# Feed-forward hidden values quantised once per tile of 704 columns instead of twice per 352

## What was changed

The seven quantising steps work on a whole tile (704 columns, two halves) once both halves are gated; their times lie beside the gate and up steps of the next tile. H1, H2 and HV get room of their own, HB is doubled, and the gating of the next half no longer waits for the quantisation of the last. GpSimd's scales, rounding and parts are once per tile too. Transposes, copies, down product and add move one unit later, and a feed-forward part is one unit longer in the table. The room set aside for software DMA is cut to 4096 bytes. The number of tiles, the products and the transposes are as before.

```diff
-GATE_AT, UP_AT, TANH_AT, HT_AT, HTC_AT = -0.75, -0.55, -0.42, 1.7, 1.8
-DOWN_AT, ADD_AT = {False: 2.05, True: 2.45}, {False: 2.6, True: 3.2}
+GATE_AT, UP_AT, TANH_AT = -0.75, -0.55, -0.42
+TILE_SCALE_AT, TILE_POOL_AT, HT_AT, HTC_AT = 0.65, 1.5, (2.45, 2.75), (2.55, 2.85)
+DOWN_AT, ADD_AT = {False: 3.05, True: 3.4}, {False: 3.6, True: 4.1}
+TILE_STEPS_AT = (0.3, 0.48, 0.56, 0.64, 0.84, 1.25, 1.4)
+PAIR_STEPS_AT = (0.0, 0.16, 0.24, 0.34, 0.54, 0.68, 0.8)
...
     for k in range(n):
         ev += [(at[k] + GATE_AT, "gate", k), (at[k] + UP_AT, "up", k), (at[k] + TANH_AT, "tanh", k), (at[k], "h", k),
-               (at[k] + 0.65, "hscale", k), (at[k] + 0.85, "hpool", k),
-               (at[k] + HT_AT, "ht", k), (at[k] + HTC_AT, "htcopy", k)]
+               (at[k // 2 * 2 + 1] + HT_AT[k % 2], "ht", k), (at[k // 2 * 2 + 1] + HTC_AT[k % 2], "htcopy", k)]
         if k % 2:
-            ev += [(at[k] + DOWN_AT[alone], "down", k // 2), (at[k] + ADD_AT[alone], "add", k // 2)]
-    return sorted(ev), t + 1.7
+            ev += [(at[k], "tile", k // 2), (at[k] + TILE_SCALE_AT, "tilescale", k // 2),
+                   (at[k] + TILE_POOL_AT, "tilepool", k // 2),
+                   (at[k] + DOWN_AT[alone], "down", k // 2), (at[k] + ADD_AT[alone], "add", k // 2)]
+    return sorted(ev), t + 2.7
...
-        BMH = sb("BMH", [P, 2, 4, HH // BLK])
+        BMH = sb("BMH", [P, 2, 4, HID // BLK])
         BMXT = sb("BMXT", [P, 2, 32], BF16)
-        BMHT = sb("BMHT", [P, 2, HH // BLK], BF16)
+        BMHT = sb("BMHT", [P, 2, HID // BLK], BF16)
+        HX = sb("HX", [P, 2, HID])
+        HV = sb("HV", [P, HID], F16)
...
-        HB = SC[:, 4800:4800 + HH]
-        H1 = SC[:, 5152:5152 + HH]
-        H2 = SC[:, 5504:5504 + HH]
-        HV = SC[:, 5856:5856 + 176].bitcast(F16)
...
-                    elif kind == "hscale":
+                    elif kind == "tilescale":
                         yield t0 + k * t
                         pool.wait_ge(hmax_ready, i + 1)
                         if i >= 2:
                             pool.wait_ge(hq_parts, 2 * i - 2)
                         scale_parts(BMH[:, i % 2, :, :], BMHT[:, i % 2, :], hscale_ready, 3 * i)
-                    elif kind == "hpool":
+                    elif kind == "tilepool":
                         yield t0 + k * t
                         pool.wait_ge(hq_ready, i + 1)
                         if i >= 1:
                             pool.wait_ge(hq_parts, 2 * i)
-                        po.tensor_tensor(HV, H1, H2, ALU.subtract).then_inc(h_rounded, 1)
+                        po.tensor_tensor(HV[:, :], H1, H2, ALU.subtract).then_inc(h_rounded, 1)
                         pool.wait_ge(h_rounded, i + 1)
-                        if i >= 2:
-                            pool.wait_ge(ht_psum, i - 1)
+                        if i >= 1:
+                            pool.wait_ge(ht_psum, 2 * i)
                         pool.wait_ge(hscale_ready, 3 * i + 3)
                         for j, scale in enumerate((BMHT[:, i % 2, :], BMH[:, i % 2, 3, :])):
-                            po.tensor_tensor(blocks(HQ[:, i % 2, j, 0:HH]), blocks(HV),
-                                             spread(scale, HH // BLK), ALU.mult).then_inc(hq_parts, 1)
+                            out = HQ[:, :, j, 0:HH].rearrange("p h (b j) -> p h b j", j=BLK)
+                            po.tensor_tensor(out, HV[:, :].rearrange("p (h b j) -> p h b j", h=2, j=BLK),
+                                             scale.rearrange("p (h b) -> p h b", h=2).unsqueeze(3)
+                                             .broadcast_to([P, 2, HH // BLK, BLK]), ALU.mult).then_inc(hq_parts, 1)
...
-                        pe.wait_ge(hq_parts, 2 * (i + 1))
+                        pe.wait_ge(hq_parts, 2 * (i // 2 + 1))
...
-            def quantise(src, t1, t2, bm, nb, floor, max_ready, number, done, t0, dt):
-                go, wait = chain[0].go, chain[0].wait
-                yield t0
+            def quantise(src, t1, t2, bm, nb, floor, max_ready, number, done, times, scaled=None):
+                mine = [0]
+                def go(ins):
+                    chain[0].go(ins)
+                    mine[0] = chain[0].n
+                def wait():
+                    dve.wait_ge(vec_chain, mine[0])
+                yield times[0]
                 ve.tensor_reduce(bm[:, 0, :], blocks(src), AX.X, ALU.max,
                                  apply_absolute_value=True).then_inc(max_ready, 1)
-                yield t0 + 0.16 * dt
+                yield times[1]
                 dve.wait_ge(max_ready, number)
                 go(ve.scalar_tensor_tensor(bm[:, 2, :], bm[:, 0, :], SIXTH_DOWN,
                                            FLOOR[:, floor:floor + 1].broadcast_to([P, nb]), ALU.mult, ALU.max))
-                yield t0 + 0.24 * dt
+                yield times[2]
                 wait()
                 go(ve.reciprocal(bm[:, 2, :], bm[:, 2, :]))
-                yield t0 + 0.34 * dt
+                yield times[3]
                 wait()
                 go(ve.tensor_tensor(blocks(t1), blocks(src), spread(bm[:, 2, :], nb), ALU.mult))
-                yield t0 + 0.54 * dt
+                if scaled is not None:
+                    scaled.append(mine[0])
+                yield times[4]
                 wait()
                 go(ve.tensor_scalar(t2.bitcast(I32), t1.bitcast(I32), EXPONENT, None, ALU.bitwise_and))
-                yield t0 + 0.68 * dt
+                yield times[5]
                 wait()
                 go(ve.tensor_scalar(t2, t2, 1.0, MAGIC, ALU.max, ALU.mult))
-                yield t0 + 0.8 * dt
+                yield times[6]
                 wait()
                 ve.tensor_tensor(t1, t1, t2, ALU.add).then_inc(done, 1)
...
+                scaled = []
+                def rows(t):
+                    if xb is XV:
+                        yield t0 + k * t
+                        dve.wait_ge(o_added, NT)
+                    yield from moments(xb, t0 + k * t, 1.0 * k, X_UP)
+                def pair(t, i):
+                    cols = slice(512 * i, 512 * i + 512)
+                    yield t0 + k * t
+                    dve.wait_ge(xn_ready, 2 * i + 2)
+                    if i >= 1:
+                        dve.wait_ge(x_rounded, i)
+                    if i >= 2:
+                        dve.wait_ge(xq_parts, 2 * i - 2)
+                    yield from quantise(XNF[:, cols], Q1, Q2, BMX[:, i % 2, :, :], 32, 1, xmax_ready, i + 1, xq_ready,
+                                        [t0 + k * (t + 0.9 * at) for at in PAIR_STEPS_AT])
+                def half(t, i):
+                    yield t0 + k * t
+                    dve.wait_ge(tanh_ready, i + 1)
+                    if i >= 1:
+                        dve.wait_ge(h_ready, i)
+                    ve.scalar_tensor_tensor(HA, TH, 1.0, B5[:, 0:HH], ALU.add, ALU.mult).then_inc(gated, 1)
+                    yield t0 + k * (t + 0.15)
+                    dve.wait_ge(gated, i + 1)
+                    dve.wait_ge(up_psum, i + 1)
+                    if i >= 2:
+                        dve.wait_ge(vec_chain, scaled[i // 2 - 1])
+                    ve.scalar_tensor_tensor(HB[:, i % 2 * HH:i % 2 * HH + HH], HA, 0.5 * DOWN * DOWN * X_UP, B6[:, 0:HH],
+                                            ALU.mult, ALU.mult).then_inc(h_ready, 1)
+                def tile(t, i):
+                    yield t0 + k * (t + TILE_STEPS_AT[0])
+                    dve.wait_ge(h_ready, 2 * i + 2)
+                    if i >= 2:
+                        dve.wait_ge(hq_parts, 2 * i - 2)
+                    if i >= 1:
+                        dve.wait_ge(h_rounded, i)
+                    yield from quantise(HB, H1, H2, BMH[:, i % 2, :, :], HID // BLK, 1, hmax_ready, i + 1, hq_ready,
+                                        [t0 + k * (t + at) for at in TILE_STEPS_AT], scaled)
+                programs = []
                 for t, kind, i in ff_times(tiles, first, alone)[0]:
                     if kind == "moments":
-                        if xb is XV:
-                            dve.wait_ge(o_added, NT)
-                        yield from moments(xb, t0 + k * t, 1.0 * k, X_UP)
+                        programs.append(rows(t))
                     elif kind == "pair":
-                        cols = slice(512 * i, 512 * i + 512)
-                        yield t0 + k * t
-                        dve.wait_ge(xn_ready, 2 * i + 2)
-                        if i >= 1:
-                            dve.wait_ge(x_rounded, i)
-                        if i >= 2:
-                            dve.wait_ge(xq_parts, 2 * i - 2)
-                        yield from quantise(XNF[:, cols], Q1, Q2, BMX[:, i % 2, :, :], 32, 1, xmax_ready, i + 1, xq_ready,
-                                            t0 + k * t, 0.9 * k)
+                        programs.append(pair(t, i))
                     elif kind == "h":
-                        yield t0 + k * t
```

(31 more changed lines are left out.)

## What the kernel has to compute

```python
def fp4_quant_dequant(x):            # blocks of 16 along the last dim
    xb = x.reshape(shape[:-1] + (shape[-1] // 16, 16))
    scale = jnp.maximum(jnp.max(jnp.abs(xb), axis=-1, keepdims=True) / 6.0, 1e-12)
    xn = xb / scale
    idx = jnp.searchsorted(_MID, jnp.abs(xn))
    return (_GRID[idx] * jnp.sign(xn) * scale).reshape(shape)

def fp4_linear(x, w):
    return jnp.einsum('bsk,nk->bsn', fp4_quant_dequant(x), fp4_quant_dequant(w))

gate = fp4_linear(x, w_gate)         # 256 -> 704
y = fp4_linear(x, w_up)              # 256 -> 704
h = jax.nn.silu(gate) * y
return fp4_linear(h, w_down)         # 704 -> 256

x = x + attn_a(layernorm(x)); x = x + ffn(layernorm(x))
x = x + attn_b(layernorm(x)); x = x + ffn(layernorm(x))
```

## Where the time went without the edit

| | before |
|---|---|
| median of 3 runs, us | 4364.67 (4353.39 to 4369.86) |
| the profiled execution, us | 4363.09 |
| its span, us | 4361.1 |
| TensorE busy, us | 3328.3 (76%) |
| VectorE busy, us | 2758.4 (63%) |
| GpSimd busy, us | 1743.2 (40%) |
| ScalarE busy, us | 1540.1 (35%) |
| mean granted TensorE clock | 0.876 |

### Profiler output for the unedited kernel

One profiled execution on the slowest core, in us unless ns is written; L12 is line 12 of the kernel. 1 busy time (PEld: TensorE's weight loads), 2 busy tenths in 40 slices (PEclk: granted clock), 3 DMA queues, 4 the chain that ended last, 5 costly groups with the idle time before them and its releaser, 6 DMA issues.

```text
span 4361.1 us, 59083 instructions
## 1 busy us (share of the span) xinstructions
PE 3328.3 (76%) x21180; PEld 1749.9 (40%) x21180; DVE 2758.4 (63%) x6518; ACT 1540.1 (35%) x3108; POOL 1743.2 (40%) x2542
## 2 busy tenths in 40 slices
PE   5558887778768877688777887678887778778876
PEld 3323443444434434354343444344443444434324
DVE  6844584956759465674657747486584856749437
ACT  2214333333324333233333333333333333333342
POOL 2621262633526143351544515354262633526216
PEclk7779898899879988799888988889898898979988
DMA  1022101121020210202102110112101121020200
GB/s 61 1 62 65 37 4 44 27 66 37 3 70 1 66 37 3 71 13 56 36 14 59 56 30 20 38 34 66 37 3 37 34 66 37 3 70 1 72 23 10
DMA packets 96893, 160.48 MB, mean 37 GB/s; under 512 B 13904, under 2 KB 33232, under 8 KB 95568
## 3 DMA queue, kind: packets, MB, share of 16 engines
q1 hardware_dynamic: 94704, 155.76, 14.0%
q10 hardware_dynamic: 1888, 0.84, 0.1%
HBM read 81.05 MB, written 58.72 MB: 32 GB/s over the span
## 4 chain that ended last, share of the span: by engine, by line
PE 34%; DVE 27%; POOL 14%; issue 12%; ACT 6%; DMA 5%; SPq 1%; POOLq 0%; ACTq 0%; DVEq 0%; another core or an unknown queue 0%
DVE NM L1480 8%; POOL HQ L756 4%; PE PS L1003 3%; PE PS L814 3%; PE PS L849 3%; DMA BIG<-content_parts_d 3%; PE PS L850 3%; PE PS L1138 3%; PE PS L1076 2%; POOL SC L750 2%; PE PS L944 2%; DVE ST L1386 2%; PE PS L1135 2%; PE PS L878 2%; POOL SC L706 1%
## 5 line engine op out<-in xcount | busy, mean ns | idle before, releaser
L1214 ACT ACTIVATE BIG<-PS 128x512 f32<-128x512 f32 (+3 forms) x1536 | 704.4, 489 | 1013.9 <-PE PS L850 1010.8
L1480 DVE TENSOR_REDUCE NM<-PS 128x1 f32<-128x512 f32 (+3 forms) x1536 | 799.0, 546 | 119.4 <-PE PS L835 87.2
L832 PE MATMUL PS<-BIG 128*128 128x512 f16 (+3 forms) x1536 | 485.8, 350 | 307.8 <-DVE NM L1480 228.6
L849 PE MATMUL PS<-BIG 128*128 128x512 f16 (+3 forms) x1536 | 525.6, 349 | 110.0 <-ACT BIG L1214 39.0
L1003 PE MATMUL PS<-WGU_hi,SC 128*128 128x352 f16 x2048 | 489.9, 331 | 59.6 <-DVE SC L1587 44.2
L680 POOL TENSOR_SCALAR_AFFINE_SELECT BIG<-BIG 128x512 f32<-128x512 f32 x256 | 179.4, 701 | 874.9 <-ACT BIG L1214 874.5
L850 PE MATMUL PS<-QX,KX 128*128 128x512 f16 (+3 forms) x1536 | 522.2, 347 | 0.0
L706 POOL TENSOR_TENSOR SC<-SC 128x512 f32<-128x512 f32 x128 | 161.8, 1264 | 760.3 <-DVE SC L1648 760.3
L832 PEld LDWEIGHTS PS<-BIG 128*128 128x128 f16 x1536 | 150.4, 100 | 570.1 <-DVE NM L1480 436.8
L814 PE MATMUL PS<-BIG,VB 128*32 128x512 f32 (+3 forms) x3072 | 362.0, 547 | 19.3 <-POOL BIG L680 19.1
L750 POOL TENSOR_TENSOR SC<-SC 128x352 f16<-128x352 f32 x256 | 238.2, 930 | 337.7 <-DVE SC L1424 327.9
(11 more groups left out here) (213 smaller groups left out, 6022.1 us busy)
## 6 DMA issues: line engine op xcount, KB each, us to landing
BIG<-rope_parts_d SPq DMA_DIRECT2D x192, 256.0 KB, 3.9
rope_parts_d<-SC SPq DMA_DIRECT2D x128, 256.0 KB, 2.4
BIG<-content_parts_d SPq DMA_DIRECT2D x128, 128.0 KB, 5.5
XU<-n_L_attn_a_hidden_states SPq DMA_DIRECT2D x8, 1024.0 KB, 6.4
content_parts_d<-SC SPq DMA_DIRECT2D x64, 128.0 KB, 2.6
XV<-XU SPq DMA_DIRECT2D x8, 1024.0 KB, 4.7
out_y<-XV SPq DMA_DIRECT2D x8, 1024.0 KB, 4.5
content_parts_d<-CLQ SPq DMA_DIRECT2D x32, 128.0 KB, 2.6
```

What stands on the lines that cost most here:

```text
L832: last = mm(o[:, 0:w], q[:, s, qt * P:(qt + 1) * P], kk[:, s, k0:k1], start=True, stop=not diagonal)
L849: mm(o[:, 0:q1 - q0], kk[:, s, kt * P:(kt + 1) * P], q[:, s, q0:q1], start=True, stop=False)
L1214: ac.activation(PT[:, n % 2, s, 0:q1 - q0], ring(u, kind)[:, 0:q1 - q0], ACT.Exp, scale=SCALE_B).then_inc(e_done, 1)
L1480: ve.tensor_reduce(out, o[:, 0:k1 - k0], AX.X, ALU.max, negate=True).then_inc(m_done, 1)
```

## Measured

Slower: a run takes 5.5% more time than it did.

| | before | after |
|---|---|---|
| median, us | 4363.66 (4 runs) | 4601.79 (4597.53 to 4606.87, 4 runs) |
| ratio to before, 95% interval | | 1.0549 (1.0526 to 1.0572) |
| profiled execution, us / span, us | 4363.09 / 4361.1 | 4601.03 / 4599.3 |
| VectorE busy, us | 2758.4 | 2645.7 |
| GpSimd busy, us | 1743.2 | 1594.9 |

A forecast was written before the change was run, and what follows sets the result against it. Beside attention VectorE was taken to bound the kernel, TensorE close behind. 4365 - 58 + 6 = 4313 us, with a little from freer overlap of the next gate with the old quantisation 4305 us, between 4225 and 4395.

The forecast's parts named there:

- VectorE's saving: Quantising steps once per 704-column tile: two short steps save some 0.4 us, five long some 0.1 each; 115 us over 128 tiles.
- nearly all fixed cost: VectorE's reciprocal in the quantising steps: 289 ns on only 22 elements, taken as nearly all fixed.
- half of the saving: Beside attention TensorE is nearly as busy as VectorE, so half of VectorE's 115 us counts as time: 58 us.
- the prediction's other case: GpSimd's 4.5 us block delays row pairs between tiles: 3 us for each of 32, about 4446 us; slower had chance 0.18.
- the 68.9 us of waiting at the pairs: TensorE's total wait for GpSimd at row-pair transposes before the change, cited as a sign for the slower case.
- a quieter GpSimd: Less GpSimd work may also shorten VectorE steps that stretch beside it; no size given.
- The later tail: Each stretch without attention ends one unit later: about 3 us net for each of two, 6 us.

The follow-up runs named there:

- small ScalarE reordering: Changed kernel with ScalarE's copies of a pair's transposes and of a tile's first half placed behind the tanh; 4587.64 us, 1.0515.
- the best variant of the changed kernel: Changed kernel with first-half copy behind tanh, between-tile pair transposes and copies later, second transposes, down product and add later, GpSimd by halves, second later; 4457.04 us, 1.0224.

## Review

### Why the prediction was wrong

**VectorE's saving had the size forecast, by luck in its parts; what it was taken to be worth did not come.** The prediction put VectorE's saving at 0.9 us for each of 128 tiles, 115 us; VectorE was busy 112.7 us less. The seven steps of a tile saved more, 1.33 us a tile, 170 us: the multiply takes 949 ns at 704 columns against twice 622, and the reciprocal 426 against twice 289, so that one was not nearly all fixed cost, as the prediction read it. The same steps of the row pairs took 44 us more. (These are sums over instructions; where two overlap, the busy time counts once.)

The step that failed is the one from work to time. The sum counted half of the saving as time, "as TensorE is nearly as busy, I count half, 58 us", from busy shares of 84% to 93%, and had no term for the waits between the engines. With all of the saving the kernel is 238 us slower; no run shows what the saving alone is worth. In the sum's place TensorE's wait for GpSimd at the row pairs between tiles rose from 4.9 to 60.5 us, and VectorE's idle time at the gating from 81.0 to 259.6 us.

**The main cause is TensorE standing still at the row pairs between tiles, the way that the prediction named as the strongest to the other side.** GpSimd's work on a whole tile (1698 + 1387 + 1479 ns = 4.6 us, in one piece) now stands ahead of its work on a row pair. TensorE's fixed order has the pair's transposes ahead of the next up product, and beside attention ahead of attention's products, so all wait. Moving the transposes and copies of the pairs between tiles 1.3 units later, on top of a small ScalarE reordering (14 us by itself, at the edge of the noise), took the kernel from 4587.6 to 4490.0 us, and took this wait from 60.9 us to nothing. That is 98 us, the largest part of the 238 us that any one edit gave back. With both edits the two stretches without attention were back at the time of before (295.4 and 167.4 us, against 296.2 and 171.6). The same move in the kernel before was not run; there it could take away no more than 4.9 us of this wait.

**About half of that wait appears without GpSimd's longer work.** With everything one unit later but still done per half, this wait was already 31.2 us. By the table of times, the likely reason is that TensorE's transposes of a tile's second half, and beside attention its down product, stood ahead of the pair's transposes and now stand behind them, so TensorE reaches them sooner.

**What the prediction's other case had right and wrong.** It took the 68.9 us of waiting at the pairs as a sign for all of them, but all except 4.9 us was at the pairs that start a feed-forward block. It had 3 us more for each of 32 pairs, 96 us. The 98 us agree with that in the total only, in part by luck: the wait itself is 1.9 us a pair, and where the rest of the 98 us was lost is not shown. That case came to 4446 us, still 156 us too fast, with a chance of 0.18.

**GpSimd's work in one piece costs time of its own, once the pairs are out of the way.** Done as two halves of 352 columns instead of one of 704, with VectorE's steps left per tile and the first half's transposes free to start sooner, it gave 68 us (4524.7 to 4457.0). While the pairs still stood in TensorE's way, halves without the later place of the second cost 29 us (4601.8 to 4630.5), and the wait at the pairs between tiles rose from 60.5 to 140.5 us. In both settings the phases of five tiles without pairs became shorter, by 3.4 and 7.0 us each. Whether it is the shorter operations or the earlier start is not shown. The prediction expected a quieter GpSimd to shorten VectorE's steps. The pair's multiply did get shorter (872 to 743 ns), but its last two steps, which now fall beside the long operations, rose from 456 to 951 and from 690 to 1164 ns.

**The later tail cost nothing by itself where the prediction put its cost, and 35 us where it put none.** The prediction had 6 us for two stretches without attention and nothing for the rest. With everything one unit later but still done per half, the kernel took 4400.4 us, 35 us more than before, none of it in the stretches without attention (293.8 and 169.8 us, before 296.2 and 171.6) and most in the phases with eight tiles (180.5 against 175.0 us, seven times). In the whole change the two stretches took 24 us more, all of it given back by the ScalarE reordering and the move of the pairs together.

**What did not carry it:** the place of VectorE's last two steps behind the next gating (putting all seven ahead of it gave nothing, 4614.7 against 4601.8 us, and cost 33 us with the pairs out of the way); ScalarE's tanh behind the copies (14 us), though it was the releaser of the longest VectorE wait; and TensorE's wait for the copy in the single PSUM bank through which both halves of a tile pass (later places took it from 52.7 to 23.5 us, and the kernel became 35 us slower).

**Open:** the best variant of the changed kernel is still 2.2% slower than before, 96 us. About half of it is in the phases with eight tiles (182.0 against 175.0 us, seven times); it was not taken apart. The 35 us that the later table costs alone can't simply be taken off: 26 us of waiting at the pairs between tiles came with it, and the best variant waits there not at all.

### What to carry to other kernels

Before counting work saved as time saved, ask who waits for the result of the first half, and what stands behind that wait in the waiter's order. A helper engine's piece of work is a latency for the engine that waits with a full queue: before lengthening it, or moving other work behind the wait, move the consumers that nobody needs yet behind those that are needed. A total of waits at one line can hide where they are: 68.9 us looked like a cost of every row pair and was one of the first pairs of a block. And the largest wait in a table need not be worth anything: halving one of 259 us gave 14 us, while removing 60 us of another gave 98 us.

### What the runs showed of the hardware

VectorE's elementwise steps with all operands in SBUF can last as long as the GpSimd operation beside them. After the change a row pair's tensor_scalar, which averages 456 ns in the kernel before, took 1.77 us beside a GpSimd operation of 1.78 us; gatings, with an input in PSUM, and reductions kept their length beside GpSimd work (0.51 and 0.89 us). The Trainium skill, "SBUF — State Buffer", section "Who interferes with whom", says that a VectorE instruction with two SBUF inputs contends with a GpSimd instruction that reads SBUF, and that a VectorE instruction in a two-port mode and one of GpSimd shut each other out for the whole instruction. The trace agrees, with 1.77 us against 0.46.

A stall can cost TensorE speed too. In the last block after the change the granted clock was 1.00 from 4485 to 4490 us; then TensorE waited 9.10 us for the gating. Behind that wait the clock was 0.50 of full speed, the lower level of 1.2 GHz, until 4510 us, and two gate matmuls together took 0.79 us where they take 0.46 us at the higher level. That stretch after, and the same place before, where the clock was 0.72 (columns: stretch and length, busy us of PE, PEld, DVE, ACT and POOL, granted clock, DMA share, GB/s):

```profile
4493.00:4508.00 15.00, 6.97 (x36) 4.27 (x37) 6.49 (x9) 2.89 (x4) 8.29 (x6) 0.50 0.00 1
```

```profile
4268.00:4283.00 15.00, 11.37 (x69) 7.07 (x67) 11.54 (x23) 3.12 (x5) 11.31 (x18) 0.72 0.01 2
```

VectorE's reciprocal took 289, 350 and 426 ns on 22, 32 and 44 elements, so about 6 ns for each further element (an estimate from these three).

Over the kernel TensorE is busy 62.8 us longer with the same 21180 matmuls, at a mean granted clock of 0.868 against 0.876.
